# A graph layer on one core: keys' halves ahead of the next tile's halves, two more seeded units, and three feed-forward tiles transposed in fp32 ahead of the maximum

## The diff under test

Three places change.

- The four units at the start: the value units of tiles 0 and 1 are now seeded with their bias by ScalarE, as the later units are, and VectorE no longer adds it. The layer norm of tile 2 moves behind the low half of the keys of tile 0, and the low half of the values of tile 0 moves between the steps that prepare the edges.
- The tiles of the first half of keys and values that have a tile two ahead (tiles 3 to 7): ScalarE takes the keys' high half and seeds the bank before it takes the high half of the tile two ahead, no longer after it. VectorE takes the keys' low half before it normalises that tile and adds the counts, no longer after.
- The feed-forward block: tiles 0 to 2 are layer-normed by ScalarE and transposed in fp32 by TensorE while the maximum is still being found, in place of 12 of 15 filler matmuls. After the maximum the transposed tiles are rounded and cast in three parts (by blocks of 128 features), and the first gate and up unit starts on a part as soon as it is there. The first chunk of nodes is 384 wide instead of 256.

```diff
-NCH = [(0, 256), (256, 256), (512, 384), (896, N - 896)]
+FIRST = 3
+NCH = [(0, 384), (384, 256), (640, 256), (896, N - 896)]
+K_PARTS = [(0, 3), (3, 6), (6, K)]
...
-        DVE_FFN = Q[2:4] + U[:1] + Q[4:5] + U[1:2] + Q[5:7] + U[2:3] + Q[7:8] + U[3:4] + Q[8:9] + U[4:5] + Q[9:] + U[5:]
+        DVE_FFN = Q[3:5] + U[:1] + Q[5:6] + U[1:2] + Q[6:7] + U[2:3] + Q[7:8] + U[3:4] + Q[8:9] + U[4:5] + Q[9:] + U[5:]
...
# TensorE, start
-            pe.wait_ge(S["kv_low"], 1)
-            node_unit(1, 0, proj[0], S["kv_full"], fresh_w=True)
-            pe.wait_ge(S["kv_low"], 2)
-            node_unit(1, 1, proj[1], S["kv_full"])
+            pe.wait_ge(S["kv_seed"], 1)
+            node_unit(1, 0, proj[0], S["kv_full"], fresh_w=True, seeded=True)
+            pe.wait_ge(S["kv_seed"], 2)
+            node_unit(1, 1, proj[1], S["kv_full"], seeded=True)
...
# TensorE, feed-forward
-            keep_busy(15)
+            for t in range(FIRST):
+                pe.wait_ge(SC["xln"], t + 1)
+                if t == 0:
+                    pe.wait_ge(SB["agg_moved"], 2 * T)
+                for j in range(2):
+                    if t > 0:
+                        pe.wait_ge(SB["mix_moved"], 2 * T - 1 + (t - 1) * (1 + j))
+                    for k in range(4):
+                        last = pe.transpose(xln_bank[t][j][:, k * P:(k + 1) * P],
+                                            xln[t][:, (4 * j + k) * P:(4 * j + k + 1) * P], ident[:, :])
+                    last.then_inc(SC["xlnT_full"], 1)
+            keep_busy(3)
             pe.wait_ge(SC["m_ready"], 1)
...
+                parts = K_PARTS if u == 0 else [(0, K)]
+                for i, (k0, k1) in enumerate(parts):
+                    if u == 0:
+                        pe.wait_ge(SC["xq_first"], i + 1)
+                    for m in range(2):
+                        for k in range(k0, k1):
+                            last = pe.matmul(pair[m][0:n, 0:w], wguT[:, 2 * k + m, b * P:b * P + n],
+                                             xqT[:, k, c0:c0 + w], start=(k == 0), stop=(k == K - 1))
+                        if k1 == K:
+                            last.then_inc(SC["gate_full"], 1)
+
+            keep_busy(12)
+            pe.wait_ge(SC["xlnT"], 2 * FIRST)
...
# ScalarE
-            first_high(0, 0)
-            first_high(1, 0)
+            first_high(0)
+            first_seed(1, proj[0], bv_b)
+            first_high(1)
+            first_seed(2, proj[1], bv_b)
             half_high(2, 0, 1)
-            first_high(0, 1)
...
+            first_v_high(0)
+            first_seed(3, proj[0], bk_b)
+            first_v_high(1)
+            first_seed(4, proj[1], bv_b)
             half_high(3, 1, 1)
...
+                k_high(s, par)
+                if not last:
+                    seed(s + 1, next_half, 0)
                 if h == 0 and not first_counts and not (fixed and t >= T - 2):
                     half_high(t + 2, par, t2 + 1)
-                k_high(s, par)
                 if i:
                     weight_high(i, 0)
-                if not last:
-                    seed(s + 1, next_half, 0)
...
+            act.wait_ge(SB["agg_full"], 2 * T)
+            for t in range(FIRST):
+                act.wait_ge(SB["b_max"], t + 1)
+                act.activation(xln[t], x2[:, t, :], ACT.Identity, bias=ln_shift[:, t:t + 1],
+                               scale=ln_rstd[:, t:t + 1]).then_inc(SC["xln"], 1)
...
+            def first_tiles():
+                for t in range(FIRST):
+                    for j in range(2):
+                        act.wait_ge(SC["xlnT_full"], 2 * t + j + 1)
+                        act.activation(xlnT[:, 4 * j:4 * j + 4, t * P:(t + 1) * P],
+                                       xln_bank[t][j][:, :].rearrange("p (k n) -> p k n", n=P), ACT.Copy).then_inc(SC["xlnT"], 1)
+                act.wait_ge(SC["xlnT"], 2 * FIRST)
+                act.wait_ge(SC["xn_columns"], 1)
+                k = slice(*K_PARTS[1])
+                act.activation(q8T[:, k, :], xlnT[:, k, :], ACT.Copy, scale=x_scale).then_inc(SC["affine"], 1)
...
# VectorE, start
-            first_bias(0, 0)
-            deviation(2, 0, 1)
+            first_bias(0)
             first_low(0, 0)
             weight_low(1, 1)
-            first_bias(1, 0)
+            first_bias(1)
+            deviation(2, 0, 1)
+            first_low(1, 0)
             normalise(2, 0)
-            first_low(1, 0)
...
             half_low(2, 0)
+            first_low(0, 1)
...
# VectorE, keys and values
                 if ahead:
                     deviation(t + 2, par, t2 + 1)
-                for g in beside_k[:-1]:
-                    count(*g)
-                if ahead:
+                    k_low(s, par)
                     normalise(t + 2, par)
-                for g in beside_k[-1:]:
-                    count(*g)
-                k_low(s, par)
-                if ahead:
+                    for g in beside_k:
+                        count(*g)
                     half_low(t + 2, par)
+                else:
+                    for g in beside_k:
+                        count(*g)
+                    k_low(s, par)
...
# VectorE, feed-forward
-            step(dve.tensor_scalar(xn, ln, max_inv, clip[:, 6:7], ALU.mult, ALU.mult))
-            dve.nop().then_inc(SC["xn_columns"], 1)
+            dve.tensor_tensor(x_scale, max_inv, clip[:, 6:7], ALU.mult).then_inc(SC["xn_columns"], 1)
+
+            def round_part(i):
+
+                k = slice(*K_PARTS[i])
+                dve.wait_ge(SC["xlnT"], 2 * FIRST)
+                step(dve.tensor_scalar(q8T[:, k, :], xlnT[:, k, :], max_inv, clip[:, 6:7], ALU.mult, ALU.mult))
+
+            def cast_part(i):
+
+                k = slice(*K_PARTS[i])
+                dve.tensor_copy(xqT[:, k, 0:FIRST * P], q8T[:, k, :]).then_inc(SC["xq_first"], 1)
...
-            xq_tile(0)
-            xq_tile(1)
+            round_part(0)
+            cast_part(0)
+            dve.wait_ge(SC["affine"], 1)
+            cast_part(1)
+            round_part(2)
+            cast_part(2)
```

More of the change, by code:

```diff
@@ L163, in gps_layer @@
         h8 = part(at, FB, NP, dt=I8)
+        q8T = part(at, K, FIRST * P, dt=I8)
+        xln = [part(XT + t * D, D) for t in range(FIRST)]
+        xlnT = part(H0 + 5 * D, K, FIRST * P)
+        xln_bank = [(bank[6], bank[7]), (bank[4], bank[0]), (bank[1], bank[5])]
         assert at + FB * NP // 4 <= EXTRA + 2 * D + NP
@@ L195, in gps_layer @@
         ln_rstd, ln_shift, xn_scale, xn_shift = ln[:, 0:T], ln[:, T:2 * T], xn[:, 0:T], xn[:, T:2 * T]
-        mx, m_col, ones, s_d, rs_d, max_inv = col(T), col(), col(), col(), col(), col()
+        mx, m_col, ones, s_d, rs_d, max_inv, x_scale = col(T), col(), col(), col(), col(), col(), col()
         x_ends, x_dev, dev = col(6), col(6), col()
@@ L217, in gps_layer @@
         SF = sems("raw_in0", "raw_in1", "wq_ready", "w16_ready", "wT_in0", "wT_in1", "diag", "drow_full")
-        SC = sems("clip_in", "c_step", "m_prev", "m_ready", "m_all", "exp", "silu_table", "h_max", "h_rs", "h_8", "hq_first", "d_row", "gus", "xn_columns", "affine", "q_ready", "qT_full",
-                  "qT_moved", "qT_evicted", "qT_in0", "qT_in1", "qT_in2", "qT_in3", "gate_full", "silu", "up_moved", "hq", "y_full", "y_moved", "y_dve", "y_pool", "wd_scaled", "wd_hi", "wd_lo", "stored")
+        SC = sems("clip_in", "c_step", "m_prev", "m_ready", "m_all", "exp", "silu_table", "h_max", "h_rs", "h_8", "hq_first", "d_row", "gus", "xn_columns", "affine", "q_ready", "xln", "xlnT_full",
+                  "xlnT", "xq_first", "qT_in0", "qT_in1", "qT_in2", "qT_in3", "gate_full", "silu", "up_moved", "hq", "y_full", "y_moved", "y_dve", "y_pool", "wd_scaled", "wd_hi", "wd_lo", "stored")
         def over_tiles(tile):
@@ L288, in gps_layer, with landed_q @@
         U = [("u", u) for u in range(len(UNIT))]
-        DVE_FFN = Q[2:4] + U[:1] + Q[4:5] + U[1:2] + Q[5:7] + U[2:3] + Q[7:8] + U[3:4] + Q[8:9] + U[4:5] + Q[9:] + U[5:]
+        DVE_FFN = Q[3:5] + U[:1] + Q[5:6] + U[1:2] + Q[6:7] + U[2:3] + Q[7:8] + U[3:4] + Q[8:9] + U[4:5] + Q[9:] + U[5:]
         AFFINE_AFTER = {("u", 0): 6, ("u", 1): 7, ("u", 2): 8, ("u", 3): 9}
-        ON_ACT = (1, 3, 5, 6, 7, 8, 9)
+        ON_ACT = (4, 5, 6, 7, 8, 9)
+        def landed_q(t):
+            return 16 * (1 if t < FIRST + 4 else 2)
         def mix_parts(t, n):
@@ L445, in _ @@
             transpose_piece(9)
-            for t in range(2, T):
-                sp.wait_ge(SC["q_ready"], t + 1)
+            for t in range(FIRST, T):
+                sp.wait_ge(SC["q_ready"], t - FIRST + 1)
                 sp.dma_start_transpose(xqT[:, :, t * P:(t + 1) * P], q16[t % 4]).then_inc(SC[f"qT_in{t % 4}"], 16)
@@ L589, in _ @@
             over_tiles(tile_b)
-            pool.wait_ge(SC["q_ready"], 10)
+            pool.wait_ge(SC["xn_columns"], 1)
+            pool.tensor_scalar(xn, ln, x_scale, None, ALU.mult).then_inc(SC["xn_columns"], 1)
+            pool.wait_ge(SC["q_ready"], T - FIRST)
```

(67 more changed lines are left out.)

## The program it belongs to

```python
xn = layernorm(x)
h = (relu(xn @ Wk + bk), xn @ Wv + bv, relu(xn @ Wq + bq))       # heads of 64; k^T v summed over all nodes
x = x + relu(A_norm @ (xn @ W) + b) + (attention(h) @ Wo + bo)    # A_norm from edge counts
def fake_quant(x, clip):
    s = sigmoid(clip) * max(abs(x)) / 127                         # maximum over all nodes and features
    return clip_(round(x / s), -128, 127) * s
xq = fake_quant(layernorm(x), clip_x)
x = x + fake_quant(silu(xq @ Wg^T) * (xq @ Wu^T), clip_down) @ Wd^T   # weights fake-quantised by row
```

## Baseline

| | before |
|---|---|
| median of three runs | 719.57 us (719.45 to 720.3) |
| profiled execution | 720.02 us, span 718.2 us |
| PE (TensorE matmul) busy | 693.8 us, 97% |
| DVE (VectorE) busy | 555.0 us, 77% |
| ACT (ScalarE) busy | 275.6 us, 38% |
| POOL (GpSimd) busy | 346.4 us, 48% |
| chain of waits that ended last | PE 74%, DVE 8%, issue 6%, POOL 4%, DMA 3% |

### Its profile

One profiled execution on the slowest core, in us unless ns is written; L12 is line 12 of the kernel. 1 busy time (PEld: TensorE's weight loads), 2 busy tenths in 40 slices (PEclk: granted clock), 3 DMA queues, 4 the chain that ended last, 5 costly groups with the idle time before them and its releaser, 6 DMA issues.

```text
span 718.2 us, 11738 instructions
## 1 busy us (share of the span) xinstructions
PE 693.8 (97%) x3800; PEld 350.3 (49%) x3800; DVE 555.0 (77%) x1042; ACT 275.6 (38%) x468; POOL 346.4 (48%) x442
## 2 busy tenths in 40 slices
PE   5998999999999999999999999999999999999996
PEld 3444444444555544566654444444444444446752
DVE  7878777888666788887897765869877779765766
ACT  5144546675554556556323334430000000004641
POOL 3775757988666778874346440011111111113317
PEclk9999999999999999999999999999999999999999
DMA  9825321565000000000000005053422122100707
GB/s 345 258 60 117 79 61 32 174 217 195 0 0 0 1 1 1 1 1 1 1 1 0 1 1 209 26 176 67 111 70 57 57 74 61 35 12 1 118 1 285
DMA packets 52804, 52.28 MB, mean 73 GB/s; under 512 B 36514, under 2 KB 37546, under 8 KB 52752
## 3 DMA queue, kind: packets, MB, share of 16 engines
q1 hardware_dynamic: 52752, 51.61, 24.2%
HBM read 37.96 MB, written 5.12 MB: 60 GB/s over the span
## 4 chain that ended last, share of the span: by engine, by line
PE 74%; DVE 8%; issue 6%; POOL 4%; DMA 3%; SPq 2%; ACT 1%; POOLq 1%; DVEq 1%; ACTq 0%
PE bank L722 14%; PE bank L891 13%; PE bank L767 13%; PE bank L646 13%; PE bank L834 12%; PE bank L939 3%; DVE counts L1470 2%; POOL hot_src L504 2%; DVE mem L1338 2%; PE bank L968 2%; PE bank L628 2%; PE bank L826 1%; DMA mem<-in_x 1%; POOLq L502 1%; DMA mem<-in_L_mix_bo 1%
## 5 line engine op out<-in xcount | busy, mean ns | idle before, releaser
L646 PE MATMUL bank<-mem 128*128 128x512 f16 x960 | 223.1, 380 | 4.8 <-ACT bank L1040 2.5
L504 POOL TENSOR_SCALAR hot_src<-iota_p,src_col 125x128 bf16<-125x128 bf16 x252 | 190.6, 771 | 14.5 <-issue 14.5
L646 PEld LDWEIGHTS bank<-mem 128*128 128x128 f16 (+1 forms) x960 | 89.4, 98 | 102.2 <-issue 5.5
L1470 DVE TENSOR_TENSOR counts<-bank,counts 128x120 f32 x328 | 92.3, 282 | 46.5 <-PE bank L628 8.3
L891 PE MATMUL bank<-mem 128*128 128x512 f16 (+1 forms) x504 | 105.5, 369 | 0.0
L722 PE MATMUL bank<-mem 128*128 128x512 f16 (+2 forms) x576 | 105.1, 339 | 0.0
L767 PE MATMUL bank<-mem 128*128 128x512 f16 x420 | 92.3, 379 | 0.0
L834 PE MATMUL bank<-mem 128*128 128x512 f16 x400 | 88.0, 379 | 0.6 <-DVE mem L1792 0.6
L891 PEld LDWEIGHTS bank<-mem 128*128 128x128 f16 x504 | 49.3, 98 | 53.7 <-issue 0.3
L722 PEld LDWEIGHTS bank<-mem 128*128 128x128 f16 (+1 forms) x576 | 55.3, 98 | 41.2
L587 POOL TENSOR_TENSOR cols<-cols 128x1 f32<-128x1 f32 x10 | 5.5, 555 | 138.9 <-DVE cols L1819 138.9
(11 more groups left out here) (192 smaller groups left out, 872.8 us busy)
## 6 DMA issues: line engine op xcount, KB each, us to landing
mem<-in_x SPq DMA_DIRECT2D x18, 512.0 KB, 3.9
out_x<-mem SPq DMA_DIRECT2D x9, 512.0 KB
mem<-in_L_mix_Wk SPq DMA_DIRECT2D x4, 1024.0 KB, 9.4
mem<-in_L_mix_Wv SPq DMA_DIRECT2D x4, 1024.0 KB, 8.5
mem<-in_L_mix_Wq SPq DMA_DIRECT2D x4, 1024.0 KB, 5.1
mem<-in_L_gnn_W SPq DMA_DIRECT2D x4, 1024.0 KB, 8.0
mem<-in_L_mix_Wo SPq DMA_DIRECT2D x4, 1024.0 KB, 6.2
mem<-in_L_ffn_w_down SPq DMA_DIRECT2D x4, 352.0 KB, 3.0
```

The lines of the kernel that those rows point to most:

```text
L504: pool.tensor_scalar(hot_src[0:EC, i, c, :], iota_p[0:EC, :], src_col[0:EC, i, c:c + 1], None, ALU.is_equal).then_inc(S["hot_src_ready"], 1)
L646: last = pe.matmul(o[:, :], xT[:, a * K + k, bass.ds(t * P, P)], w16[i][:, k, b, :], start=(at == 0 and not seeded), stop=(at == len(parts ...
L1470: dve.tensor_tensor(window, agg[i][:, k * WC:(k + 1) * WC], window, ALU.add).then_inc(S["adj_added"], 1)
```

## Measured

The edit cost 0.78% of the run time.

The change makes the kernel slower: 725.42 us (725.29 to 725.69) against 719.6 us (719.45 to 720.3) beside it, a ratio of 1.0078 (95% interval 1.0066 to 1.009). The forecast was 713.7 us with a range of 711.9 to 716.3.

What follows compares the result with a forecast made beforehand. TensorE, busy 97% of the span, was taken to bound the kernel; 1.5 us at the start, 2.5 us in five key and value tiles and 1.9 us in the feed-forward block sum to 5.9 us: 719.6 to 713.7 us, range 711.9 to 716.3.

Steps and rivals of the forecast that it cites:

- The way to a slower kernel that was named: Five tiles: first count behind keys' low half, VectorE idles 1.5 us each, TensorE stops 7.5 us, 723.7 us; slower: chance 0.05.
- The gain in tiles 3 to 7: Tiles of keys and values: keys' low half fills VectorE's idle 0.69 us, seed comes earlier; 0.5 us each, 2.5 us.
- The start: First units: TensorE's waits of 1.30 and 1.01 us go, edge preparation gives back perhaps 0.8 us; 1.5 us gained.
- The feed-forward block: After the maximum: rounding and casting 1152 columns takes about 1.65 us, first gate matmul 2.1 us earlier; 1.9 us gained.

## Looking back

### Why the prediction was wrong

**What it left out decided.** The prediction followed the moved seed only in the five tiles that normalise a tile two ahead (tiles 3 to 7); what the move does in any other tile it put at nothing, without a reason. The moved lines of ScalarE stand in the code of every tile of keys and values, though, and between the old and the new place of the seed also stood the high half of a weight block, which four other tiles take (the last two of the first half, the first two of the second). There VectorE's order was left as it was: counts, keys' low half, weights' low half. Before, ScalarE took the weights' high half while VectorE was still at its counts and the keys' low half. After, it waits for that low half, seeds (0.60 us) and then takes the weights' high half (1.89 us), so VectorE idles 2.50 us in each of the four tiles, 10.0 us against 1.1 us before. VectorE has little time to spare there and carries most of the delay into the counts: TensorE's waits for counts in these tiles are 8.3 us instead of 1.3 us. This is the main cause, shown from both sides: that exchange alone in the kernel before made it 8.5 us slower (719.89 to 728.43 us), and taking it alone out of the changed kernel made that 8.4 us faster (725.42 to 717.04 us).

**The clock took a part of it.** After two stops of TensorE of about 3 us (2.97 and 3.16 us) the next twelve matmuls took 4.44 and 3.93 us instead of 2.75 us, 1.69 and 1.18 us more, at a granted clock of 0.58 in the 4 us after the first of them and 0.76 in the 5 us from 170 us on. Behind the stops of 1.26 and 0.94 us twelve took 2.75 us. The sum closes: 8.3 us of stops plus 2.9 us at the lower clock less the 1.3 us of stops for counts that these tiles had before are 9.9 us, and the trace shows 9.95 us lost from the product of keys and values in tile 8 to that four tiles later. Of these, 0.93 us came back in the next tile, where the kernel before stops 0.71 us for counts and the changed one does not, and 0.61 us by the maximum's matmul, where a wait of 0.6 us for VectorE is gone. That leaves 8.4 us, what the exchange measured.

**The way to a slower kernel that was named had the right wait and the wrong reason.** It said that TensorE would stop 7.5 us for late counts since the first count now stands behind the keys' low half in tiles 3 to 7. The stops for counts did come, 8.3 us, but in the four tiles that split weights. With the new order of tiles 3 to 7 alone the kernel was 1.2 us faster (718.66 against 719.89 us), so that order costs nothing, and that the 723.7 us named there lie near the measured 725.42 us is luck.

**The gain in tiles 3 to 7 was mis-sized.** Forecast: 0.5 us a tile, 2.5 us, since the keys' low half would fill VectorE's idle 0.69 us and the seed would come early. TensorE's 2.5 us of waits for the seed did go to nothing. But the turn got no shorter: from product to product 12.36 us after, 12.33 us before. The step that failed here is that the keys' low half would fill VectorE's idle time. In its new place it waits itself for ScalarE's high half, 0.85 to 0.95 us a tile, where before VectorE idled 0.69 us for GpSimd and 0.22 to 0.33 us for ScalarE; and TensorE's wait moved to the third count group of each tile, about 0.5 us for the one-hot columns that VectorE makes behind the counts. Only about 1 us, won once at the first of these tiles, stayed; alone, this order measured 1.2 us.

**The start was mis-sized.** Forecast: 1.5 us, from 2.3 us of waits less 0.8 us given back to the preparation of the edges. That preparation gave back 1.23 us, the next key unit began 0.79 us earlier, and 0.51 us of it was left at the product in tile 3. One of the integer steps of the preparation took 1.25 us where it took 0.36 us before. In the changed kernel it began at 32.03 us, beside a memset on GpSimd (31.28 to 33.08 us); before, it began at 31.66 us, behind that memset (29.75 to 31.56 us). That the memset made it slow was not tried.

**The feed-forward block came near, in part by luck.** Forecast: first gate matmul 2.1 us earlier, 1.9 us kept. Measured from the maximum's matmul: 1.66 us earlier (3.68 us instead of 5.34 us), 1.47 us kept. From the start of the rounding to the first gate matmul it took 2.41 us, not the 1.65 us of the forecast; but the rounding began 1.27 us after the maximum's matmul instead of 1.65 us, which the forecast had not counted. The rounding itself was sized well (0.88 us for 1152 columns). The cast was priced by 0.65 us for 1024 columns, 0.73 us for 1152, and took 1.35 us. The three blocks of its source touch in memory, its destination is three rows of 384 that lie apart; with parts of two and four rows the casts took 0.58 us for 768 and 0.96 us for 1536 columns, and 0.79 us more were won in the block (31.12 us instead of 31.91 us to the second maximum). The Trainium skill, VectorE: DVE Perf Modes, "What auto-detection actually checks", gives two elements a cycle to operands that are not all 16-bit when a single source and the destination lie in SBUF and their outermost dimensions are both even or equal; the casts agree with it if the source's three touching blocks count as one run, 1347 ns with three rows against 959 ns with four.

**The sum as it came out.** Behind tiles 3 to 7 the kernel was 1.56 us ahead (0.51 us from the start, 1.05 us in these tiles), and the feed-forward block won 1.47 us, about 3.0 us in place of the forecast 5.9 us. Against them stand the 8.4 us of the exchange on ScalarE, so the sum by the trace is 5.4 us lost, as the spans have it (718.2 to 723.6 us). With the exchange taken out the kernel was 2.85 us faster than before; with it in, 5.8 us slower.

### What to carry to other kernels

When a line is moved in code that all tiles share, go through every instruction it now passes, for each kind of tile, also those that only a few tiles have, and ask which engine waits for the one that was passed. An instruction that depends on nothing recent (here the high half of a loaded weight block) belongs into the time in which its engine would wait anyway; put behind an instruction that waits for another engine, it becomes that engine's wait. A wait that is taken away need not shorten the turn: the seed that came 0.5 us late was visible in the waits, but with it gone TensorE waited as long for VectorE, whose own idle time in the tile had only changed its cause.

### What was not expected of the hardware

A cast on VectorE from three blocks that touch to three separate rows took 1347 ns for 1152 columns, more than one of 1536 columns to four rows (959 ns). And stops of TensorE of about 3 us cost more than themselves: 1.69 and 1.18 us of slower matmuls behind them, where behind stops of 1.26 and 0.94 us twelve matmuls took 2.75 us as undisturbed ones do.
